# Values loaded in whole rows and spread by GpSimd, and bias products on the rows of pass 2

**Profile.** How to read it: one execution, slowest core, us unless ns; L and a number is a source line. 1 busy time by engine, 2 the same in 40 slices (tenths; PEclk the granted TensorE clock), 3 DMA queues, 4 the chain that set the end, 5 groups by cost and what they waited for, 6 DMA issues and landing times. The chain is left out here.

```text
span 4415.9 us, 68543 instructions
## 1 busy us (share of the span) xinstructions
PE 3798.5 (86%) x25148; PEld 1935.7 (44%) x25148; DVE 2942.8 (67%) x4421; ACT 2758.0 (62%) x5420; POOL 800.4 (18%) x696
## 2 busy tenths in 40 slices
PE   7632999999999999999999999999999999562783
PEld 4311544444444444444444444444444444452552
DVE  3214777777777777777777777777777774467354
ACT  4320577777777777777777777777777777110352
POOL 0000111111111121111111111111111111232574
PEclk8865899999999999999999999999999999775897
DMA  6657566556555565665556666555565551550455
GB/s 200 213 189 155 127 153 164 133 131 134 129 128 128 130 149 127 138 136 130 127 126 142 137 138 132 133 129 126 134 143 137 132 129 37 201 199 1 108 139 136
DMA packets 549883, 604.82 MB, mean 137 GB/s; under 512 B 164192, under 2 KB 496576, under 8 KB 529088
## 3 DMA queue, kind: packets, MB, share of 16 engines
q1 hardware_dynamic: 515232, 559.76, 52.2%
q0 software_dynamic: 13312, 20.98, 2.6%
q10 hardware_dynamic: 21024, 19.93, 1.4%
HBM read 358.49 MB, written 245.21 MB: 137 GB/s over the span
## 5 line engine op out<-in xcount | busy, mean ns | idle before, releaser
L268 ACT ACTIVATE a_probs<-a_ps_ring 128x512 f32<-128x512 f32 x4096 | 2166.3, 600 | 762.8 <-PE a_ps_ring L399 615.0
L329 DVE TENSOR_REDUCE a_maxima<-a_ps_a 128x1 f32<-128x1024 f32 x1024 | 1254.1, 1225 | 778.4 <-PE a_ps_a L369 555.3
L335 DVE CUSTOM_DVE_ANT_1 a_s_win<-a_ps_b,a_bias_win 128x1024 f32<-128x1024 f32 x960 | 1173.7, 1223 | 57.7 <-PE a_ps_b L369 54.5
L450 PE MATMUL a_ps_acc<-a_probs,a_v_head 128*32 128x512 f32 x8192 | 1132.8, 626 | 0.0
L244 POOL TENSOR_TENSOR a_s_win<-a_s_win,a_neg_max 128x1024 f32<-128x1024 f32 (+2 forms) x320 | 487.7, 1545 | 2793.2 <-DVE a_neg_max L344 2793.2
L399 PE MATMUL a_ps_ring<-a_q_st,a_ka 64*128 64x512 f32 (+3 forms) x2304 | 864.4, 422 | 9.3 <-issue 1.9
L399 PE MATMUL a_ps_ring<-a_q_st,a_kb 64*128 64x512 f32 (+3 forms) x2048 | 735.7, 415 | 0.0
L369 PE MATMUL a_ps_a<-a_ka,a_q_st 64*128 64x512 f32 (+3 forms) x1664 | 612.4, 436 | 107.7 <-DVE a_maxima L329 107.4
L399 PEld LDWEIGHTS a_ps_ring<-a_q_st,a_kb 64*128 64x128 f32 x2048 | 348.1, 194 | 633.3 <-ACT a_bias_rows L275 251.5
L399 PEld LDWEIGHTS a_ps_ring<-a_q_st,a_ka 64*128 64x128 f32 x2304 | 418.4, 186 | 457.4 <-issue 237.7
L369 PE MATMUL a_ps_b<-a_kb,a_q_st 64*128 64x256 f32 (+3 forms) x1664 | 591.5, 370 | 0.8 <-DVE a_maxima L335 0.5
(11 more groups left out here) (209 smaller groups left out, 2914.5 us busy)
## 6 DMA issues: line engine op xcount, KB each, us to landing
between_skew<-a_bias_rows SPq DMA_DIRECT2D x256, 512.0 KB, 6.4
a_bias_win<-between_skew SPq DMA_DIRECT2D x128, 512.0 KB, 5.7
a_bias_win<-between_skew SPq DMA_DIRECT2D x128, 384.0 KB, 5.6
a_ka<-between_ka_parts SPq DMA_DIRECT2D x128, 272.0 KB
a_q_st<-between_q_parts SPq DMA_DIRECT2D x128, 256.0 KB
a_kb<-between_kb_parts SPq DMA_DIRECT2D x128, 256.0 KB
a_ka<-between_ka_parts SPq DMA_DIRECT2D x128, 136.0 KB
between_q_parts<-p_parts SPq DMA_DIRECT2D x32, 512.0 KB
```

The costliest lines, as they stand in the source:

```text
L268: act.activation(probs[:, 4 * (n % 2) + c, :], ps_ring[unit % 3][:, :], ACT.Exp).then_inc(ring_used, 1)
L329: dve.tensor_reduce(maxima[buf][:, t, 0:1], ps_a[:, :], AX.X, ALU.max).then_inc(max_a, 1)
L335: dve.tensor_tensor_reduce(out=kept, in0=ps_b[:, :].rearrange("p (a w) -> p a w", a=2), in1=bias_win[:, 0:t + 2:t + 1, :], scale=1.0, scal ...
L450: last = pe.matmul(ps_acc[32 * c:32 * c + 32, :], v_head[r % SLOTS][:, n, :], probs[:, 4 * (n % 2) + c, :], start=n == 0, stop=n == NT - 1)
```

**Old kernel.**

| What | Value |
| --- | --- |
| Time, median of 3 (lowest to highest) | 4,396.01 us (4,373.06 to 4,399.52) |
| The profiled execution's own time | 4,417.61 us |
| Its span | 4,415.9 us |
| TensorE (PE) busy | 3,798.5 us, 86% |
| VectorE (DVE) busy | 2,942.8 us, 67% |
| ScalarE (ACT) busy | 2,758.0 us, 62% |
| GpSimd (POOL) busy | 800.4 us, 18% |
| DMA packets, of those under 512 B | 549,883, 164,192 |

**Task.**

```python
B, H, D, K, l = 4, 16, 16, 64, 2048
qh = qh / math.sqrt(d)
scores = jnp.einsum('bhid,bhjd->bhij', qh, kh)
rel = jnp.clip(pos[None, :] - pos[:, None], -K, K) + K
bias_r = jnp.einsum('bhid,rd->bhir', qh, rel_pe)
bias = jnp.take_along_axis(bias_r, jnp.broadcast_to(rel[None, None], (b, h, l, l)), axis=-1)
attn = jax.nn.softmax(scores + bias, axis=-1)
out = jnp.einsum('bhij,bhjd->bhid', attn, vh)
```

**Modification.** Queries get four buffers (QS) in place of three, and their two halves are loaded apart: the rows of pass 2 (64 to 127) are loaded two pairs ahead, the keys as before. The bias products read queries and position rows from partitions 64 to 111 in place of 0 to 47, and they are issued in the second unit of an even tile, ahead of its transposes; their place in the ring is behind the first exponential unit of that tile, in place of behind the fourth. Values are loaded to a plain tile of 128 x 272 floats (v_in), and GpSimd copies them to the padded one. The diff is cut to its core.

```diff
@@ -67,11 +67,12 @@
 
-        q_st = [sb(f"q_st{j}", [P, L], F32R) for j in range(SLOTS)]
+        q_st = [sb(f"q_st{j}", [P, L], F32R) for j in range(QS)]
         ka = [sb(f"ka{j}", [P, LA], F32R) for j in range(SLOTS)]
         kb = [sb(f"kb{j}", [P, L], F32R) for j in range(SLOTS)]
         pe_st = sb("pe_st", [P, RB], F32R)
-        v_head = [sb(f"v_head{j}", [P, NT, 32], F32) for j in range(SLOTS)]
+        v_in = [sb(f"v_in{j}", [P, NT, VW], F32) for j in range(2)]
+        v_head = [sb(f"v_head{j}", [P, NT, 32], F32) for j in range(3)]
         bias_rows = sb("bias_rows", [P, NT, RB], F32)
@@ -94,8 +95,10 @@
         loaded1 = [sem(f"loaded1_{j}") for j in range(SLOTS)]
-        loaded2 = [sem(f"loaded2_{j}") for j in range(SLOTS)]
-        v_loaded = [sem(f"v_loaded{j}") for j in range(SLOTS)]
+        q_loaded2 = [sem(f"q_loaded2_{j}") for j in range(QS)]
+        k_loaded2 = [sem(f"k_loaded2_{j}") for j in range(SLOTS)]
+        v_loaded = [sem(f"v_loaded{j}") for j in range(2)]
+        v_spread = sem("v_spread")
         half_a = sem("half_a")
@@ -123,41 +126,48 @@
             for at, n in ((0, 2), (2, 1)):
-                sp.dma_start(pe_st[at * D:(at + n) * D, :].bitcast(F32),
+                sp.dma_start(pe_st[64 + at * D:64 + (at + n) * D, :].bitcast(F32),
                              pe_parts[0:n, :, :].rearrange("a d r -> (a d) r")).then_inc(pe_loaded, 16)
 
-            def load_pair(s, base, loaded):
-                j = s % SLOTS
+            def load_queries(s, base, loaded):
                 for part, at, n in ((0, 0, 2), (1, 2, 1)):
                     src = q_parts[bass.ds(s, 1), part:part + 1, :, :].rearrange("s a d l -> (s a) d l")
-                    sp.dma_start(q_st[j][base + at * D:base + (at + n) * D, :].bitcast(F32),
-                                 src.broadcast_to([n, D, L])).then_inc(loaded[j], 16)
-                for dst, parts in ((ka[j], ka_parts), (kb[j], kb_parts)):
+                    sp.dma_start(q_st[s % QS][base + at * D:base + (at + n) * D, :].bitcast(F32),
+                                 src.broadcast_to([n, D, L])).then_inc(loaded, 16)
+
+            def load_keys(s, base, loaded):
+                for dst, parts in ((ka[s % SLOTS], ka_parts), (kb[s % SLOTS], kb_parts)):
                     for at, n in ((0, 2), (2, 1)):
                         sp.dma_start(dst[base + at * D:base + (at + n) * D, :].bitcast(F32),
-                                     parts[bass.ds(s, 1), 0:n, :, :].rearrange("s a d l -> (s a d) l")).then_inc(loaded[j], 16)
+                                     parts[bass.ds(s, 1), 0:n, :, :].rearrange("s a d l -> (s a d) l")).then_inc(loaded, 16)
 
             def load_pass1(s):
                 if s < SLOTS:
                     sp.wait_ge(ones_done, 6 * s + 6)
                 else:
                     sp.wait_ge(max_b, NT * (s - SLOTS + 1))
-                load_pair(s, 0, loaded1)
-
-            def load_pass2(s):
+                load_queries(s, 0, loaded1[s % SLOTS])
+                load_keys(s, 0, loaded1[s % SLOTS])
+
+            def load_queries2(s):
+                if s < QS:
+                    sp.wait_ge(ones_done, min(6 * s + 6, 6 * SLOTS + 2))
+                else:
+                    sp.wait_ge(ring_ready, RING[("exp", s - QS + 2, LAG - 1, 3)] + 1)
+                load_queries(s, 64, q_loaded2[s % QS])
+
+            def load_keys2(s):
                 if s < SLOTS:
                     sp.wait_ge(ones_done, 6 * s + 6)
                 else:
                     sp.wait_ge(ring_ready, RING[("exp", s - SLOTS + 2, LAG - 1, 3)] + 1)
-                load_pair(s, 64, loaded2)
+                load_keys(s, 64, k_loaded2[s % SLOTS])
 
             def load_values(s):
-                if s >= SLOTS:
-                    sp.wait_ge(av_done, NT * (s - SLOTS + 1))
-                if s < SLOTS:
-                    sp.wait_ge(values_zero, s + 1)
-                sp.dma_start(v_head[s % SLOTS][:, :, 0:VW], values[bass.ds(s, 1), :, :].rearrange(
-                    "s p (n w) -> (s p) n w", w=VW)).then_inc(v_loaded[s % SLOTS], 16)
+                if s >= 2:
+                    sp.wait_ge(v_spread, s - 1)
+                sp.dma_start(v_in[s % 2][:, :, :], values[bass.ds(s, 1), :, :].rearrange(
+                    "s p (n w) -> (s p) n w", w=VW)).then_inc(v_loaded[s % 2], 16)
 
@@ -166,7 +176,7 @@
             def store_shift(s):
-                row, j = 64 + KROWS, s % SLOTS
+                row, j = 64 + KROWS, s % QS
                 sp.wait_ge(ring_used, RING[("shift", s + 1)] + 1)
@@ -200,8 +210,9 @@
                     load_pass1(s + 2)
+                    load_queries2(s + 2)
                 if has_pair(s + 1):
-                    load_pass2(s + 1)
+                    load_keys2(s + 1)
                 if has_pair(s - 2):
@@ -212,9 +223,11 @@
 
+            load_queries2(0)
             load_pass1(0)
+            load_queries2(1)
             load_pass1(1)
-            load_pass2(0)
+            load_keys2(0)
             load_values(0)
@@ -243,6 +256,14 @@
 
+            def spread_values(s):
+                pool.wait_ge(values_zero, 3)
+                pool.wait_ge(v_loaded[s % 2], 16 * (s // 2 + 1))
+                if s >= 3:
+                    pool.wait_ge(av_done, NT * (s - 2))
+                pool.tensor_copy(v_head[s % 3][:, :, 0:VW], v_in[s % 2][:, :, :]).then_inc(v_spread, 1)
+
+            spread_values(0)
             for s in range(NH):
@@ -255,12 +276,15 @@
                 shift_tiles(s, buf, 12, NT - 1)
+                if has_pair(s + 1):
+                    spread_values(s + 1)
 
         @block.scalar
         def _(act):
-            def exps(s, t):
+            def exps(s, t, us):
                 r, n = block_of(s, t)
-                for u, c in enumerate(chunks(n)):
+                for u in us:
+                    c = chunks(n)[u]
                     if u == 0 and NT * r + n > 1:
@@ -293,11 +317,13 @@
                     if has_exp(s, t):
-                        exps(s, t)
+                        exps(s, t, (0,))
+                    if t % 2 == 0 and has_pair(s + 1):
+                        keep_bias(s, t)
+                    if has_exp(s, t):
+                        exps(s, t, (1, 2, 3))
                     if t == LAG and has_pair(s - 2):
                         keep_acc(s - 2)
-                    if t % 2 == 0 and has_pair(s + 1):
-                        keep_bias(s, t)
                     if t == 0 and has_pair(s - 1):
@@ -415,11 +441,11 @@
             def bias_pair(s, t):
-                unit, j = RING[("bias", s, t)], (s + 1) % SLOTS
+                unit, j = RING[("bias", s, t)], (s + 1) % QS
                 free_ring(unit)
                 out = ps_ring[unit % 3]
                 for h in range(2):
-                    last = pe.matmul(out[:, h * RB:(h + 1) * RB], q_st[j][0:KROWS, (t + h) * P:(t + h + 1) * P], pe_st[0:KROWS, :],
+                    last = pe.matmul(out[:, h * RB:(h + 1) * RB], q_st[j][64:64 + KROWS, (t + h) * P:(t + h + 1) * P], pe_st[64:64 + KROWS, :],
                                      start=True, stop=True)
@@ -442,18 +468,19 @@
                 if n == 0:
-                    pe.wait_ge(values_zero, SLOTS)
-                    pe.wait_ge(v_loaded[r % SLOTS], 16 * (r // SLOTS + 1))
+                    pe.wait_ge(v_spread, r + 1)
                     if r > 0:
                         pe.wait_ge(acc_kept, r)
                 for c in range(NC):
-                    last = pe.matmul(ps_acc[32 * c:32 * c + 32, :], v_head[r % SLOTS][:, n, :], probs[:, 4 * (n % 2) + c, :],
+                    last = pe.matmul(ps_acc[32 * c:32 * c + 32, :], v_head[r % 3][:, n, :], probs[:, 4 * (n % 2) + c, :],
                                      start=n == 0, stop=n == NT - 1)
                 last.then_inc(av_done, 1)
 
             def step(s):
                 if has_pair(s + 1):
-                    pe.wait_ge(loaded1[(s + 1) % SLOTS], 96 * ((s + 1) // SLOTS + 1))
+                    pe.wait_ge(q_loaded2[(s + 1) % QS], 32 * ((s + 1) // QS + 1))
+                if has_pair(s):
+                    pe.wait_ge(loaded1[s % SLOTS], 96 * (s // SLOTS + 1))
                 for t in range(NT):
@@ -466,10 +493,10 @@
                             pass1_bank(s, t, u)
+                        if u == 1 and t % 2 == 0 and has_pair(s + 1):
+                            bias_pair(s, t)
                         if win and u == 1:
                             pass2_win(s, t, u, True)
-                        if u == 3 and t % 2 == 0 and has_pair(s + 1):
-                            bias_pair(s, t)
                         if u == 3 and has_weigh(s, t):
@@ -529,8 +557,9 @@
         for t in range(NT):
-            units += [("exp", s, t, u) for u in range(4) if has_exp(s, t)]
+            units += [("exp", s, t, u) for u in range(1) if has_exp(s, t)]
             units += [("bias", s, t)] if t % 2 == 0 and has_pair(s + 1) else []
```

(16 more changed lines are left out.)

**Forecast.** The prediction took TensorE to set the attention's pace, with a stall behind VectorE's window wait once per pair. Its terms, 115 + 67 + 128 = 310 us, take 4,396 to about 4,090 us, range 4,010 to 4,220.

**Outcome.** The edit saved 5.2% of the run time.

| Kernel | Median, us | Runs | Ratio to before, 95% interval |
| --- | --- | --- | --- |
| before | 4,396.01 | 3 | |
| changed | 4,160.75 (4,158.98 to 4,162.12) | 3 | 0.9479 [0.9428, 0.9529] |

The change is faster by 5.2%, 235 us. The span of the profiled execution fell from 4,415.9 to 4,157.3 us, by 259 us. The copies of the accumulator, one per pair, show where: before they ran from 526.9 to 3,758.4 us, after from 527.2 to 3,502.9 us. That is 51.3 us and 47.2 us for each of the 63 steps between them, so nearly all of the gain, 4.1 us in each of 64 pairs, lies in the attention. DMA packets under 512 B fell from 164,192 to 33,120, which is 64 times the 2,048 of one value load.

A forecast was written before the change was run, and what follows sets the result against it.

The forecast's parts named there:

- main cause: SyncE's queue at each pair: small-packet value load and skew write delay the next window read, so VectorE waits 3.3 us per pair.
- a stall of TensorE behind VectorE: Attention, once per pair: TensorE stands 1.8 us while VectorE waits for the window; removing it gives 115 us.
- the low clock behind it: Attention after the stall: mean granted clock 0.96, 133 us in all, half counted as gain, 67 us.
- 128 us for the bias products: Attention, pass 2 unit: about half of the bias products' 0.50 us runs beside pass 1, 0.25 us x 8 x 64.
- The place of the read: SyncE's queue: the next pair's window read is issued about five microseconds before it is needed.
- an advance of 10 us: SyncE's queue: contiguous values let the skew write issue about 10 us earlier, more than the longest wait of 5.1 us.
- the wait for ScalarE's copy of the bias products: Attention: at most 0.8 us, moves to another unit and is counted as unchanged.
- the mechanism that the prediction named for the other side: Even tiles: TensorE's last unit waits for the bias copy, 0.6 us x 512, 307 us, about 4,520 us; slower by over 1%: 0.04.
- The reason given for the term: Bias products in attention: on the rows of pass 2 about half runs beside pass 1, worth 128 us.
- the spread of the values on GpSimd: GpSimd, 18% busy: copying values to the padded tile is off the path.

**Why the prediction was right in its direction and its main cause, and one term was too large.**

The prediction was 4,090 us (4,010 to 4,220) from three terms: 115 us for a stall of TensorE behind VectorE, 67 us for the low clock behind it, 128 us for the bias products. The measured time is 4,160.75 us, 235 us below before, where 310 us were forecast.

**The main cause, right.** The measured gain comes for the most part from the window stall, in which VectorE waits at the start of a pair for the bias window read from DRAM, and from the low clock behind it. SyncE issued the value load, 2,048 packets of 68 bytes, ahead of the skew write on which the next pair's first window read depends. In the pair read, the write took 10.44 us to issue and the read was issued 2.0 us ahead of the end of the pair (2.1 us in the median of all pairs). VectorE waited 3.3 us per pair, and TensorE behind it about 1.8 us. With the value part alone (contiguous loads, spread by GpSimd) the kernel took 4,199.63 us, 192 us less than the 4,391.78 us of before beside it, and the window wait fell from 152.0 to 24.3 us in 2,400 us. With the small packets kept and only the value load moved behind that window read it took 4,207.35 us. The forecast for stall and clock, 115 + 67 = 182 us, stands against these 192 us. That they are so close is in part luck. The prediction counted half of the clock's 133 us, since other causes might keep the clock low. None did: the granted clock rose all the way, from 0.96 to 1.00. No run measured the stall and the clock apart: if the stall gave its 115 us, 77 us are left for the clock by the medians. In the profiled executions, from which the terms were read, the difference is 223 us (4,417.61 against 4,194.58), which would leave 108 us.

**The place of the read, imprecise.** The prediction put the window read about five microseconds ahead of its need. It was issued 2.0 us ahead, and 5.5 us lay between the issue and VectorE's start (1,543.44 and 1,548.98 us). The conclusion, that an advance of 10 us clears the wait, held: the lead became 13.1 us, 12.9 in the median, and the window wait fell from 152.0 to 2.6 us in 2,400 us.

**The bias products, mis-sized: 128 us forecast, 39 us measured.** The step that failed took the time on TensorE for the whole price: about half of 0.50 us would run beside pass 1, in each of 512 even tiles, and the wait for ScalarE's copy of the bias products would move elsewhere and counted as unchanged. (The 0.50 us is the length of the two products; the next group started 0.43 us behind them.) On TensorE alone the saving was near that size: 0.43 us went from the end of an even tile, and the second unit grew by 0.22 us. But the copy by ScalarE now stands behind the first exponential of the tile, and TensorE's last unit of the tile needs the bank that it frees. In one even tile read before and after, that wait took back 0.13 of the 0.21 us saved on TensorE. An undisturbed pair went from 48.0 to 47.4 us, and 0.43 of these 0.6 us are one odd tile, ahead of which ScalarE used to run two copies in a row. With the bias copy cut to an eighth of its columns the kernel took 4,103.41 us, another 57 us less, so the copy does hold TensorE. It holds every other even tile, which went from 3.16 to 2.92 us; the others stayed at 3.16 us, and in one of those that was read, a transpose waits 0.27 us for the first exponential of the tile. That TensorE's last unit would wait for the copy is the mechanism that the prediction named for the other side, at 0.6 us in each even tile, 307 us. It is real and about a fifth of that size.

**The reason given for the term, wrong.** The prediction put the saving down to the rows of pass 2, which let products run beside pass 1. With the products back on the rows of pass 1 but in the new place the kernel took 4,160.85 us, the same. With the copy cut to an eighth the two choices differ by 5 us (4,103.41 on the rows of pass 2 and 4,108.53 on those of pass 1). So the 39 us don't come from the rows but with the new place of the bias products and of their copy. The split load of the queries, which came with it, was not tested by itself. The Trainium skill, "TensorE: Matmul & The Clock Gate", section "Part 3: Packing small matmuls — row/col tiling", says that weight loads overlap with products in flight only when their row groups differ, which would favour the rows of pass 2; a paragraph ahead of that it also allows a load into the background weight buffer. In the trace with the rows changed back a bias weight load on the rows of pass 1 starts at 1,510.83 us, together with the pass 1 product on these rows, and the measured difference of 0 to 5 us decides.

**Not in the prediction: the parts overlap.** Alone, the bias part made the kernel 128 us faster (4,263.76 us), with the window wait down from 152.0 to 117.7 us and the clock up from 0.96 to 0.99. Beside the value part, which alone gave 192 us, it adds only 39 us, because the stall it shortens is gone already. The forecast of 128 us for it would have looked exact to anyone who timed that part alone, for a cause that it did not name.

**Left aside rightly:** the spread of the values on GpSimd, 0.416 us per pair. No other engine waited for it.

**What to carry to other kernels.**

Where one queue issues everything, look at what stands ahead of the transfer that ends the longest wait, and put bulky or finely cut transfers behind it; here moving the value load behind the window read was worth 184 us, and making it contiguous 192. When work moves to a slot where the busiest engine has room, follow the ring as well: who must empty the bank, and what does the producer need it for next. And time two parts both alone and together, since parts that shorten the same stall do not add.

**What the runs showed of the hardware that was not expected.**

- Two 512-column products of 64 rows each, one on each half of TensorE's rows, start together, and the next two start 0.34 us later (1,502.07 and 1,502.41 us). A bias product on the rows of one of them could start after 0.23 us (1,510.83 to 1,511.06 us). The product beside that one, on the other half, had 384 columns in place of 512, so the two cases are not quite alike. Why the pair takes 0.34 us is not shown.
- From the start of the two bias products to the next group it was 0.43 us at the end of a tile, in the kernel before (1,528.88 to 1,529.31 us), and 0.33 us behind a pass 1 product, in the kernel with the rows changed back (1,511.06 to 1,511.39 us). The cause was not isolated.
- 2,048 packets of 68 bytes held up the issue of the 512 KB skew write behind them: 10.44 us in the kernel before and 7.19 us with the value load moved, against 2.61 us for one ahead of them. Over stretches of 300 us between 700 and 3,400 us of the kernel before, the 16 DMA engines were only 57% to 61% busy.
